# Attention on one Trainium2 core: transposition banks that alternate by score tile, and the mask of 512 columns of every odd tile added on TensorE

### What is the reference?

```python
scores = jnp.einsum('bhqd,bhkd->bhqk', q / math.sqrt(HEAD_DIM), k)
scores = scores + attention_bias                 # 2 x 16 x 2048 x 2048, fp32
scores = jnp.where(src_mask, -jnp.inf, scores)   # 2 x 1 x 2048 x 2048
probs = softmax(scores)
ctx = jnp.einsum('bhqk,bhkd->bhqd', probs, v)
```

### Which lines change?

The chunks of a tile change banks by its parity (`near`): chunk 0 and chunk 3 of an even tile use bank 0, of an odd tile bank 1, and chunk 1 uses the other. Chunk 0 of a tile then no longer shares a bank with chunk 3 of the tile before; its wait for VectorE's copy moves to between chunk 0 and chunk 1. Two other waits of the transpositions, for the exponential and for ScalarE's last copy, move ahead of the query-key product. GpSimd adds the mask to all 2048 columns of even tiles and to 1536 columns of odd tiles; TensorE adds the last 512 columns of odd tiles with one extra matmul. The load of a mask tile now waits, as the load of the queries does, until the last query-key product of the tile group that used the buffer before.

```diff
-    PE_MASKED = 0
+    PE_COLS = MM
...
-        def masked_at(n):
-            return masked.at(n - n // SLOTS - 1)
+        def pe_cols(n):
+            return PE_COLS if n % 2 else 0
+        def near(n):
+            return n % 2
...
                     if it >= 2:
-                        sp.wait_ge(masked.sem, masked_at((it - 1) * HG - 1))
-                        sp.wait_ge(qk_done.sem, qk_done.at((it - 2) * HG))
+                        sp.wait_ge(masked.sem, masked.at((it - 1) * HG - 1))
+                        sp.wait_ge(qk_done.sem, qk_done.at((it - 1) * HG - 1))
                     sp.dma_start(mask[:, j], mask_v[it // NT // NG, it % NT]).then_inc(mask_in[j].sem, 16)
...
-                    if n % SLOTS == PE_MASKED:
-                        continue
                     pool.wait_ge(bias_in[n % SLOTS].sem, bias_in[n % SLOTS].at(n // SLOTS))
-                    pool.tensor_tensor(scores[:, n % SLOTS], scores[:, n % SLOTS], mask[:, it % 2], ALU.add).then_inc(masked.sem, 1)
+                    part = scores[:, n % SLOTS, 0:seq - pe_cols(n)]
+                    pool.tensor_tensor(part, part, mask[:, it % 2, 0:seq - pe_cols(n)], ALU.add).then_inc(masked.sem, 1)
...
-                    if s == PE_MASKED:
+                    if h == 1:
                         pe.wait_ge(mask_in[j].sem, mask_in[j].at(body))
...
-                                         start=True, stop=s != PE_MASKED)
-                        if s == PE_MASKED:
+                                         start=True, stop=(c + 1) * MM <= seq - pe_cols(s))
+                        if (c + 1) * MM > seq - pe_cols(s):
                             last = pe.matmul(ps_s[:, c * MM:(c + 1) * MM], ident16[:], mask[:, j, c * MM:(c + 1) * MM],
                                              start=False, stop=True)
...
+                def turn_ready(n):
+                    pe.wait_ge(exp_done.sem, exp_done.at(n))
+                    if exists(n - 1, n_heads):
+                        pe.wait_ge(moved_act.sem, moved_act.at(2 * (n - 1) + 1))
+
                 def turn_most(n, slot):
-                    before = exists(n - 1, n_heads)
-                    pe.wait_ge(exp_done.sem, exp_done.at(n))
-                    if before:
+                    turn(n, slot, 0, near(slot))
+                    if exists(n - 1, n_heads):
                         pe.wait_ge(moved_dve.sem, moved_dve.at(2 * (n - 1) + 1))
-                    turn(n, slot, 0, 0)
-                    if before:
-                        pe.wait_ge(moved_act.sem, moved_act.at(2 * (n - 1) + 1))
-                    turn(n, slot, 1, 1)
+                    turn(n, slot, 1, 1 - near(slot))
                     turn(n, slot, 2, 2)

                 def turn_last(n, slot):
                     pe.wait_ge(moved_act.sem, moved_act.at(2 * n))
-                    turn(n, slot, 3, 0)
+                    turn(n, slot, 3, near(slot))
...
                 def step(p, s, gp, new_group, pair, body):
+                    if exists(p - 2, n_heads):
+                        turn_ready(p - 2)
                     if exists(p, n_heads):
                         qk(p, s, gp, new_group, pair, body)
...
-                    if n % SLOTS == PE_MASKED:
-                        dve.wait_ge(bias_in[n % SLOTS].sem, bias_in[n % SLOTS].at(n // SLOTS))
-                    else:
-                        dve.wait_ge(masked.sem, masked_at(n))
+                    dve.wait_ge(masked.sem, masked.at(n))
...
-                        move(n - 2, 3, 0)
+                        move(n - 2, 3, near(n))
...
                 def move(n, c):
+                    bank = near(n) if c == 0 else 1 - near(n)
...
-                    act.activation(probsT[:, unit(n, c)], ps_t[:, c].rearrange("p (i m) -> p i m", m=P), ACT.Copy).then_inc(moved_act.sem, 1)
+                    act.activation(probsT[:, unit(n, c)], ps_t[:, bank].rearrange("p (i m) -> p i m", m=P), ACT.Copy).then_inc(moved_act.sem, 1)
```

### Where does the old version spend its time?

How to read it: one execution, slowest core, us unless ns; L and a number is a source line. 1 busy time by engine, 2 the same in 40 slices (tenths; PEclk the granted TensorE clock), 3 DMA queues, 4 the chain that set the end, 5 groups by cost and what they waited for, 6 DMA issues and landing times. The chain is left out here.

```text
span 4300.5 us, 89161 instructions
## 1 busy us (share of the span) xinstructions
PE 4087.6 (95%) x35860; PEld 3233.8 (75%) x35860; DVE 2849.2 (66%) x3673; ACT 2378.4 (55%) x3410; POOL 2249.6 (52%) x923
## 2 busy tenths in 40 slices
PE   6996999999999999999999976999999999999977
PEld 4884777777777777777777765888888888888853
DVE  5664888888888888888888854444334434554436
ACT  3554888888888788887888732322233311221113
POOL 1114898989898898888889601222222111122105
PEclk9998999999999999999999987999999999999978
DMA  6879999999999899998988573000011200211032
GB/s 211 296 286 301 336 343 327 342 327 335 340 335 338 307 332 336 334 342 300 345 329 315 211 230 115 20 20 20 23 37 39 87 20 20 89 37 40 10 112 79
DMA packets 316562, 888.50 MB, mean 207 GB/s; under 512 B 40292, under 2 KB 139620, under 8 KB 246692
## 3 DMA queue, kind: packets, MB, share of 16 engines
q1 hardware_dynamic: 303204, 862.53, 57.2%
q10 hardware_dynamic: 11952, 19.93, 1.4%
q0 software_dynamic: 1168, 3.02, 0.2%
HBM read 776.31 MB, written 109.05 MB: 206 GB/s over the span
## 5 line engine op out<-in xcount | busy, mean ns | idle before, releaser
L634 POOL TENSOR_TENSOR scores<-scores,mask 128x2048 f32<-128x2048 f32 x448 | 1827.7, 4123 | 318.4 <-DMA scores<-in_fside_Bx16xSxS 318.4
L735 DVE CUSTOM_DVE_ANT_0 scores<-ps_s,scores 128x2048 f32<-128x2048 f32 x512 | 1173.3, 2292 | 271.2 <-PE ps_s L649 144.4
L659 PE MATMUL ps_t<-ident,scores 128*128 128x128 f32 x8192 | 1119.2, 280 | 1.8 <-DVE probsT L742 1.8
L659 PEld LDWEIGHTS ps_t<-ident,scores 128*128 128x128 f32 x8192 | 886.7, 141 | 241.2 <-DVE probsT L742 128.4
L761 ACT ACTIVATE scores<-scores,neg_top 128x2048 f32<-128x2048 f32 x512 | 1026.4, 2005 | 40.7 <-DVE neg_top L735 30.9
L1218 ACT ACTIVATE act_out<-up,b 128x512 f32<-128x512 f32 x256 | 176.2, 688 | 986.5 <-PE up L127 986.4
L742 DVE COPY probsT<-ps_t 128x512 f32<-128x512 f32 x1024 | 693.5, 688 | 8.6 <-PE ps_t L659 7.6
L649 PE MATMUL ps_s<-keys,queries 128*128 128x512 f32 x2048 | 651.5, 436 | 49.7 <-DMA keys<-scratch_k 23.0
L768 ACT ACTIVATE probsT<-ps_t 128x512 f32<-128x512 f32 x1024 | 551.7, 589 | 61.9 <-PE ps_t L659 54.0
L693 PE MATMUL ps_pv<-probsT,values 128*32 128x128 f32 x16384 | 556.0, 276 | 0.9 <-DVE probsT L742 0.9
L693 PEld LDWEIGHTS ps_pv<-probsT,values 128*32 128x32 f32 x16384 | 418.6, 109 | 86.8 <-issue 86.6
(11 more groups left out here) (291 smaller groups left out, 5176.3 us busy)
## 6 DMA issues: line engine op xcount, KB each, us to landing
scores<-in_fside_Bx16xSxS SPq DMA_DIRECT2D x512, 1024.0 KB, 6.8
mask<-scratch_mask SPq DMA_DIRECT2D x128, 512.0 KB, 8.2
queries<-scratch_q SPq DMA_DIRECT2D x512, 64.0 KB, 3.5
keys<-scratch_k SPq DMA_DIRECT2D x128, 256.0 KB, 7.5
scratch_q<-parts SPq DMA_DIRECT2D x64, 256.0 KB, 4.4
scratch_k<-parts SPq DMA_DIRECT2D x64, 256.0 KB, 3.0
scratch_mask<-mask_rows SPq DMA_DIRECT2D x32, 512.0 KB, 5.0
x_ffn<-scratch_x SPq DMA_DIRECT2D x16, 1024.0 KB, 5.6
```

The lines of the kernel that those rows point to most:

```text
L634: pool.tensor_tensor(scores[:, n % SLOTS], scores[:, n % SLOTS], mask[:, it % 2], ALU.add).then_inc(masked.sem, 1)
L659: last = pe.transpose(ps_t[:, bank, i * P:(i + 1) * P], scores[:, slot, kt * P:(kt + 1) * P], ident[:])
L735: dve.tensor_tensor_reduce(out=part, in0=ps_s[:], in1=part, scale=-1.0, scalar=-LOW, op0=ALU.add, op1=ALU.min, accum_out=neg_top[:, n % HG ...
```

### What were the times without the change?

| | value |
|---|---|
| profiled execution | 4302.4 us, span 4300.5 us |
| PE busy | 4087.6 us, 95% of the span |
| DVE busy | 2849.2 us, 66% |
| ACT busy | 2378.4 us, 55% |
| POOL busy | 2249.6 us, 52% |
| POOL mask add, 2048 columns (L634) | 448 times, mean 4123 ns |
| DVE copy of a transposed chunk (L742) | 1024 times, mean 688 ns |
| mask load, 512 KB | 128 times, 8.2 us from issue to landing |
| bias load, 1024 KB | 512 times, 6.8 us from issue to landing |
| query load, 64 KB | 512 times |
| key load, 256 KB | 128 times |

### Did it help?

Change in run time: -0.4%.

The kernel takes 4279.27 us after the change (median of 7 runs, 4276.39 to 4289.32) against 4298.19 us before, a ratio of 0.996 with a 95% interval of 0.9948 to 0.9972: faster by about 19 us, a quarter of the forecast 77 us. The profiled execution took 4284.81 us, its span is 4283.0 us.

A forecast was written before the change was run, and what follows sets the result against it. With the 0.29 us wait removed, the prediction saw the single score bank and the DMA as bounds, both at 3.78 us, and took 3.85 us a tile: 512 x (4.00 - 3.85) = 77 us less, 4221 us, range 4185 to 4270.

The forecast's parts named there:

- the ring through the single score bank: Attention tile: score 2.29, TensorE restart some 0.1, product 1.17, 0.13 to next score, 3.69 us; 3.78 with half a mask matmul.
- the forecast tile: Average attention tile after the change, taken as 3.85 us against 4.00 before, over 512 tiles.
- both of its bounds: Per attention tile: score bank with half a mask matmul, 3.78 us; DMA at 355 GB/s for 1.34 MB, 3.78 us.
- way to the other side: Late mask load starts GpSimd late in 128 groups, 1.1 us each reaching VectorE: 141 us lost, 4362 us; slower: chance 0.08.
- room for a delay: VectorE's idle time showed hardly any wait for GpSimd, so a later mask load could be absorbed.

### Why the prediction missed

The prediction had the direction, and missed the size: it said 77 us less, with a range of 4185 to 4270 us, and the kernel ended at 4279.27 us, 19 us less. In the profiled runs shorter tiles gave 35 us, and longer stalls took 18 of them back.

**The main cause: TensorE's own stream of work sets the time of a tile in the steady stretches, and it shortened by 0.08 us, not by the 0.29 us of the wait.** TensorE's weight loads waited 0.29 us for VectorE's copy before each tile's transpositions. The prediction took that wait for time in which TensorE stood still, removed it whole, and passed to the next bound that it saw: the ring through the single score bank (VectorE's score must end before the next query-key product may start), 3.69 us a tile. That step failed. The wait lay beside the four matmuls of the query-key product, which were still running: they ended 0.14 us after the wait did. With the wait gone the twelve weight loads of the transpositions took 1.46 us where they had taken 1.29 us. A tile without a mask matmul went from 3.91 to 3.83 us in the kernel after, and also in a run with the bank change alone (and the waits that move with it), which gained 31.9 us (about 35 us by its medians, less 6 us of added stalls). With a quarter of the value products taken off TensorE, on top of a smaller mask load, that tile fell from 3.82 to 3.69 us: the ring was sized rightly, but it was not the next bound. Both signs stood in the trace of the kernel before: 300.00 us of matmul in a stretch of 300 us, and the time of the twelve loads without a wait, 1.45 us in the tiles whose mask TensorE added, where they follow the mask matmuls directly. With 1.46 us for them, the weight loads of a tile and the gaps between them come to 0.76 + 1.46 + 0.17 + 0.81 + 0.20 + 0.42 = 3.82 us.

The Trainium skill (Perfetto Trace Analysis, Identifying the Most-Contended Engine) says that matmul busy time is no good measure of how close a kernel is to TensorE's limit, and wants the weight loads' share looked at instead, beside the share of the peak arithmetic. The weight loads' share agrees: it rose from 80% to 83% of a stretch of 300 us as the tiles became shorter, while the matmuls' share fell from 100% to 99%. But it was the matmuls' 100% before that warned that the wait of the loads was hidden, so here both numbers were needed.

**The mask matmul was sized too low.** The prediction priced it at 0.18 us from averages. In the stream it costs 0.24 us: odd tiles, which have it, take 4.07 us and even ones 3.83, and without that matmul the odd tile took 3.84. With one such matmul in every second tile this is 0.03 us of the forecast tile, at most 15 of its 77 us, since the 3.85 us a tile that the prediction took was a round figure above both of its bounds. The steady tile ends at 3.95 us on average, not at 3.85; before it was 4.02. So the tile gained 0.07 us and not 0.15. In the profiled runs, where the attention gained 17 us, that is 42 of the 60 us by which the forecast missed; the other 18 are the stalls told of below.

**Redistributing the mask gained next to nothing.** GpSimd's sum and TensorE's sum are as before. With the mask change alone, the kernel was 5.3 us faster than before; with the banks alone, 31.9; with both, 18.9. The average of the tile medians is 3.95 us with the banks alone as with both.

**The late mask load hurts, but not in the way that was forecast.** The prediction's way to the other side was GpSimd starting a group of tiles late, so that VectorE waits for it; those waits rose only from 2.0 to 11.7 us between 500 and 2400 us. What happened is that the mask load, now issued with the query loads, stands closer ahead of the store of the context, and the store lands later. ScalarE waits for that store before it may write again (45.5 us in 26 waits in the same stretch, none before), and holds up TensorE. The tiles' time above their median, start-up and loop turns left out, went from 1.9 to 24.4 us (with start-up and loop turns it is 18 us more). With three quarters of the mask loaded at the early place again, bytes unchanged, it was 4.3 us and the kernel 15.6 us faster than the change. The expected room for a delay existed on GpSimd's side; the store had none.

**The DMA is close, but it is not what holds the steady tile.** With the mask load cut by fifteen sixteenths the DMA share fell from 0.99 to 0.88 and the tile stayed at 3.82 and 4.07 us. With the mask matmul left out and all bytes kept, the steady tile fell as it should (57 us in sum from the medians), but the stalls grew from 24 to 61 us, and the gain over the change was 23 us. The rate that the prediction took for the DMA was not reached, though: it reckoned with 355 GB/s, 3.78 us for the 1.34 MB of a tile. Without the mask matmul a stretch of 200 us moved 348 GB/s, the most that was read, by which 1.34 MB take 3.85 us; a stretch of 300 us moved 342 GB/s at a DMA share of 1.01, 3.92 us, and its tiles averaged 3.96 us, stalls included. But that run had the late mask load as well. So it stays open whether the DMA would have allowed the forecast tile if TensorE had.

### What carries over to other kernels?

In this kernel a wait of TensorE's weight loads was worth only a part of its length, 0.08 of 0.29 us, because matmuls were running beside it. Look first at what the matmuls do during such a wait, then look for a tile of the same kernel where it does not occur, and take the time from there. Before passing to "the next bound", add up the engine's own stream, gaps included, with the durations that it has when nothing waits. When a load is moved later, follow the small transfers behind it in the same queue: one of them may free a buffer that an engine needs.

### What was not expected of the hardware?

- The same twelve weight loads of transpositions take 1.29 us after the wait of 0.29 us and 1.46 when issued straight behind the weight loads of the 512-column products.
- A single 512-column matmul of a 16-bit identity adds 0.24 us to TensorE's stream although its weight load takes 0.10 us; 0.27 us of idle time stands ahead of that load.
- TensorE's weight loads sit idle 0.17 us before the value products, which use 32 columns of the array, and 0.20 us after them, in nearly every tile of every kernel of this study. The Trainium skill (TensorEngine Tiling (Array Packing), Key Properties) says that a change of tiling mode drains TensorE; the places of these gaps agree, and no run here varied the mode.
- A context store of 64 KB landed in a median of 5.7 us before and 7.6 us after; the longest took 12.1 and 15.0 us.
